# The second expert stage's shift and 1/std moved to VectorE on the down product, with W2 centred beforehand and expert numbers read in groups

### What does this kernel compute?

```python
xn = _layernorm(x, axis=-1)
...
logits = xt @ Wr + br
p = jax.nn.softmax(logits, axis=-1)
probs, idx = jax.lax.top_k(p, K)            # K = 2, E = 8, D = 128, F = 512
probs = probs / probs.sum(axis=-1, keepdims=True)
h = jnp.einsum('td,edf->etf', xt, W1) + b1[:, None, :]
h = _layernorm(jax.nn.relu(h), g1, be1)     # over F: (h - mu) * rsqrt(var + EPS) * g + b
y = jnp.einsum('etf,efd->etd', h, W2) + b2[:, None, :]
y = _layernorm(jax.nn.relu(y), g2, be2)     # over D
gate = (jax.nn.one_hot(idx, E, dtype=x.dtype) * probs[..., None]).sum(axis=1)
out = jnp.einsum('te,etd->td', gate, y)
```

### What was edited?

- The hidden rows go to TensorE as they leave the ReLU, not normalised. g1 * W2 has the mean over its 512 rows taken off (W2 is centred), so that the product needs no mean of the hidden row. VectorE multiplies the product by 1/std of the hidden row and adds the shift, in one instruction that reads PSUM. ScalarE's ReLU of the output then reads SBUF.
- ScalarE's 128x512 normalisation is gone, and a 128x128 one of the output rows is new, in place of two passes of GpSimd.
- The shift matmul is gone. The shift now stands in all 128 partitions, so b2 is loaded as a broadcast (512 KB in place of 4 KB), behind W1, b1 and the wait for the turned pairs. The folds make be1 @ W2 and g1 @ W2 (the mean) with their left operand broadcast to 128 columns: four folds of 16 matmuls in place of four of ten. VectorE adds two of them to b2, and ScalarE copies two as the mean.
- GpSimd takes the mean off W2 after it has multiplied by g1.
- Expert numbers are read for four tiles at once: eight numbers of a table on TensorE and on VectorE, four on GpSimd, without checks of bounds.
- VectorE waits at the end of the stage for GpSimd's last read of `yn`, which shares memory with `prT`.

```diff
         g2_rep, be2_rep = [raw1_all[:, n * E * D:(n + 1) * E * D].rearrange("p (e d) -> p e d", e=E) for n in range(2)]
-        shift_row = raw1_all[0:1, 2 * E * D:].rearrange("p (e d) -> p e d", e=E)
...
-        expert_f = sb("expert_f", [P, TILES1])
+        expert_w = sb("expert_w", [P, TILES1 + 4])
+        expert_f = expert_w[:, 1:TILES1 + 1]
+        quads1 = sb("quads1", [P, TILES1 // 4, 3, 4], I32)
...
-        b2_row = hT[0:1, :, :, :].rearrange("p a c t -> p (a c t)")
+        mean_rep = hT[:, :, :, :].rearrange("p a c t -> p (a c) t")
...
+        yn = prT[:, 0, 0:2 * D].rearrange("p (a d) -> p a d", a=2)
         hst = sb("hst", [P, 2, 2, 6])
...
+        hrs = sb("hrs", [P, 4, 2])
...
         def pe_hidden(pe, m, j, par):
-            pe.wait_ge(m.h, j + 1)
+            pe.wait_ge(m.h if m is M0 else m.relu, j + 1)
             pe.wait_ge(m.hte, j)
             for c in range(HC):
                 mm = nc.tensor.transpose(bank[4][:, bass.ts(c, P)], hh[:, par, bass.ts(c, P)], ident[:, :])
             mm.then_inc(m.ht, 1)
 
-        def pe_down(pe, m, j, par, weights, shift=None):
+        def pe_down(pe, m, j, par, weights):
             pe.wait_ge(m.hte, j + 1)
-            pe.wait_ge(m.ye if m is M0 else m.yr, j)
+            pe.wait_ge(m.ye if m is M0 else m.yz, j)
             for c in range(HC):
-                mm = nc.tensor.matmul(bank[5][:, 0:D], hT[:, par, c, :], weights(c), start=(c == 0),
-                                      stop=(c == HC - 1 and shift is None))
-            if shift is not None:
-                mm = nc.tensor.matmul(bank[5][:, 0:D], ones_f[:, :], shift, start=False, stop=True)
+                mm = nc.tensor.matmul(bank[5][:, 0:D], hT[:, par, c, :], weights(c), start=(c == 0), stop=(c == HC - 1))
...
+            j = first
+            while j < 4:
+                of(j, j)
                 j += 1
+            with eng.Fori(1, TILES1 // 4 - 1) as i:
+                for k in range(4):
+                    of(4 * i + k, k, i)
+            for j in range(TILES1 - 4, stop):
+                of(j, j)
 
         def ok1(j):
             return in_range(j, TILES1)
+
+        UP, OUT, BIAS = range(3)
+
+        def quads(eng, i, first):
+
+            loaded = nc.values_load_multi_w_load_instructions(
+                quads1[0:1, bass.ds(i, 1), first:first + 2, :].rearrange("p a w k -> p (a w k)"),
+                engines=[eng], min_val=0, max_val=E - 1,
+                skip_runtime_bounds_check_because=CLAMPED)[1]
+            return {first: loaded[0:4], first + 1: loaded[4:8]}
...
-                pe_down(pe, M1, j, par, lambda c: w2_w[:, bass.ds(e, 1), c, :].rearrange("p a d -> p (a d)"),
-                        shift_row[:, bass.ds(e, 1), :].rearrange("p a d -> p (a d)"))
-
-            def step(j, s, kind):
-
-                e_down = pe_expert(pe, expert1, j - 1, E - 1) if ok1(j - 1) else None
-                e_up = pe_expert(pe, expert1, j + 3, E - 1) if ok1(j + 3) else None
+                pe_down(pe, M1, j, par, lambda c: w2_w[:, bass.ds(e, 1), c, :].rearrange("p a d -> p (a d)"))
+
+            held = {}
+
+            def step(j, s, q, i):
+
                 if ok1(j):
                     pe_hidden(pe, M1, j, s)
+                    if q == 0:
+                        held.update(quads(PE_ENGINE, i, UP))
+                    e_up, e_down = held[UP][q], held[OUT][q]
+                else:
+                    e_down = pe_expert(pe, expert1, j - 1, E - 1) if ok1(j - 1) else None
+                    e_up = pe_expert(pe, expert1, j + 3, E - 1) if ok1(j + 3) else None
                 if ok1(j + 4):
                     rows(j + 4, s)
                 if ok1(j - 1):
...
-            def step(j, s, kind):
-                if not isinstance(j, int) or -1 <= j < TILES1 + 2:
-
-                    act.wait_ge(M1.var, j + 2)
-                    nc.scalar.activation(hsd[:, s, :], hmv[:, s, :, 1], ACT.Sqrt, bias=eps[:, :]).then_inc(M1.sd, 1)
+            def step(j, s, q, i):
                 if ok1(j):
                     act.wait_ge(M1.ht, j + 1)
                     if not isinstance(j, int) or j >= 2:
                         act.wait_ge(M1.dn, j - 1)
                     nc.scalar.activation(hT[:, s, :, :].rearrange("p c t -> p (c t)"), bank[4][:, :], ACT.Copy).then_inc(M1.hte, 1)
+                if not isinstance(j, int) or -1 <= j < TILES1 + 2:
+
+                    act.wait_ge(M1.var, j + 2)
+                    nc.scalar.activation(hsd[:, s, :], hmv[:, s, :, 1], ACT.Sqrt, bias=eps[:, :]).then_inc(M1.sd, 1)
                 if ok1(j + 2):
                     act.wait_ge(M1.add, j + 3)
+                    if not isinstance(j, int) or j >= 0:
+                        act.wait_ge(M1.ht, j + 1)
+                        act.wait_ge(M1.stat, j + 1)
                     nc.scalar.activation(hh[:, s, :], sg[:, s, :], ACT.Relu).then_inc(M1.relu, 1)
                 if ok1(j + 4):
                     act.wait_ge(M1.xt, j + 5)
                     if not isinstance(j, int) or j >= -2:
                         act.wait_ge(M1.u, j + 3)
                     nc.scalar.activation(xsT[:, s, :], bank[6][:, 0:P], ACT.Copy).then_inc(M1.xe, 1)
+                if ok1(j - 2):
+                    act.wait_ge(M1.sh, j - 1)
+                    if not isinstance(j, int) or j >= 4:
+                        act.wait_ge(M1.yg, j - 3)
+                    nc.scalar.activation(yn[:, s, :], yb[:, s, :], ACT.Identity, bias=hsh[:, s:s + 1],
+                                         scale=hrs[:, q, 1:2]).then_inc(M1.yn, 1)
                 if ok1(j - 1):
-                    act.wait_ge(M1.dn, j)
-                    if not isinstance(j, int) or j >= 3:
-                        act.wait_ge(M1.yg, j - 2)
-                    nc.scalar.activation(yb[:, 1 - s, :], bank[5][:, 0:D], ACT.Relu).then_inc(M1.yr, 1)
-                if ok1(j + 1):
-                    act.wait_ge(M1.sh, j + 2)
-                    v = hh[:, 1 - s, :]
-                    nc.scalar.activation(v, v, ACT.Identity, bias=hsh[:, s:s + 1], scale=hrs[:, s, 0:1]).then_inc(M1.h, 1)
+                    act.wait_ge(M1.yz, j)
+                    nc.scalar.activation(yb[:, 1 - s, :], yb[:, 1 - s, :], ACT.Relu).then_inc(M1.yr, 1)
             run1(act, step, -4, TILES1 + 2)
...
+            held = {}
+
+            def step(j, s, q, i):
                 h, y = ok1(j + 1), ok1(j - 2)
-
-                e = expert_of(dve, j + 2) if ok1(j + 2) else None
+                if not ok1(j):
+                    e = expert_of(dve, j + 2) if ok1(j + 2) else None
+                    e_out = expert_of(dve, j - 1) if ok1(j - 1) else None
                 if not isinstance(j, int) or -1 <= j < TILES1 + 2:
 
...
                     i1.then_inc(M1.stat, 1)
+                    if ok1(j):
+                        if q == 0:
+                            held.update(quads(DVE_ENGINE, i, OUT))
+                        e, e_out = held[BIAS][q], held[OUT][q]
                     dve.wait_ge(M1.stat, j + 2)
-                    if not isinstance(j, int) or j >= 4:
-                        dve.wait_ge(M1.yn, j - 3)
                     nc.vector.memset(turnstile[:, 2:3], 0.0)
...
                     dve.wait_ge(M1.sd, j + 2)
-                    nc.vector.reciprocal(hrs[:, s, :], hsd[:, s, :]).then_inc(M1.rst, 1)
+                    if not isinstance(j, int) or j >= 4:
+                        dve.wait_ge(M1.yn, j - 3)
+                    nc.vector.reciprocal(hrs[:, q, :], hsd[:, s, :]).then_inc(M1.rst, 1)
                     dve.wait_ge(M1.rst, j + 2)
-                if h:
-                    nc.vector.scalar_tensor_tensor(hsh[:, s:s + 1], hmv[:, s, 0, 0:1], -1.0, hrs[:, s, 0:1], ALU.mult,
+                if y:
+                    nc.vector.scalar_tensor_tensor(hsh[:, s:s + 1], hmv[:, s, 1, 0:1], -1.0, hrs[:, q, 1:2], ALU.mult,
                                                    ALU.mult).then_inc(M1.sh, 1)
+                if ok1(j - 1):
+                    dve.wait_ge(M1.dn, j)
+                    if not isinstance(j, int) or j >= 3:
+                        dve.wait_ge(M1.yn, j - 2)
+                    nc.vector.scalar_tensor_tensor(yb[:, 1 - s, :], bank[5][:, 0:D], hrs[:, (q + 2) % 4, 0:1],
+                                                   shift_rep[:, bass.ds(e_out, 1), :].rearrange("p a d -> p (a d)"),
+                                                   ALU.mult, ALU.add).then_inc(M1.yz, 1)
...
-            def step(j, s, kind):
-
-                e = expert_of(pool, j)
-                pool.wait_ge(M1.rst, j + 4)
-                v = yb[:, s, :]
-                nc.gpsimd.tensor_tensor(v, v, hmv[:, s, 1, 0:1].broadcast_to([P, D]), ALU.subtract).then_inc(M1.ym, 1)
-                pool.wait_ge(M1.ym, j + 1)
-                nc.gpsimd.tensor_tensor(v, v, hrs[:, s, 1:2].broadcast_to([P, D]), ALU.mult).then_inc(M1.yn, 1)
+            held = []
+
+            def step(j, s, q, i):
+
+                if q == 0:
```

(114 more changed lines are left out.)

### Where does the old version spend its time?

How to read it: one execution, slowest core, us unless ns; L and a number is a source line. 1 busy time by engine, 2 the same in 40 slices (tenths; PEclk the granted TensorE clock), 3 DMA queues, 4 the chain that set the end, 5 groups by cost and what they waited for, 6 DMA issues and landing times.

```text
span 725.1 us, 16632 instructions
## 1 busy us (share of the span) xinstructions
PE 670.7 (92%) x4556; PEld 434.1 (60%) x4557; DVE 505.3 (70%) x1852; ACT 436.7 (60%) x1165; POOL 219.8 (30%) x363
## 2 busy tenths in 40 slices
PE   3899999996898999999998899999989999999996
PEld 2666777665465565656564466666666565656563
DVE  5753555478558988787878566666647888787885
ACT  2422443364456667676766687787757676766754
POOL 1653000084170057400000155555557790000000
PEclk9999999999899999999999899999999999999999
DMA  8981111016500011100000011111101100000011
GB/s 264 294 238 41 38 44 43 26 42 184 237 1 1 2 33 52 42 0 0 0 0 0 28 43 43 40 40 43 30 26 53 52 8 0 0 0 0 1 30 30
DMA packets 47566, 37.18 MB, mean 51 GB/s; under 512 B 4833, under 2 KB 41505, under 8 KB 47394
## 3 DMA queue, kind: packets, MB, share of 16 engines
q1 hardware_dynamic: 44450, 30.34, 13.9%
q0 software_dynamic: 3072, 6.30, 2.9%
HBM read 24.30 MB, written 12.32 MB: 51 GB/s over the span
## 4 chain that ended last, share of the span: by engine, by line
PE 68%; DVE 11%; issue 7%; ACT 7%; POOL 3%; DMA 2%; SPq 1%; DVEq 0%; ACTq 0%; POOLq 0%
PE bank L440 9%; PE bank L669 8%; PE bank L390 7%; PE bank L344 6%; PE bank L403 6%; PE bank L662 5%; PE bank L866 4%; PE bank L363 4%; PE bank L453 3%; DVE prT L418 3%; PE bank L656 3%; PE bank L672 2%; PE bank L654 2%; ACT pr L510 2%; POOL xn L1296 2%
## 5 line engine op out<-in xcount | busy, mean ns | idle before, releaser
L510 ACT ACTIVATE pr<-sm,nmax 128x128 f32<-128x128 f32 (+3 forms) x272 | 149.9, 553 | 121.8 <-DVE nmax L565 121.2
L565 DVE CUSTOM_DVE_ANT_0 sm<-bank,maskw 128x128 f32<-128x128 f32 (+3 forms) x272 | 122.5, 487 | 12.9 <-issue 10.0
L403 PE MATMUL bank<-ident,pr 128*128 128x128 f32 x680 | 108.1, 284 | 16.8 <-DVE prT L418 6.9
L403 PEld LDWEIGHTS bank<-ident,pr 128*128 128x128 f32 x680 | 73.4, 141 | 62.4 <-DVE nmax L565 33.9
L576 DVE TENSOR_SCALAR pr<-pr,rinv 128x128 f32<-128x128 f32 (+3 forms) x272 | 103.0, 418 | 5.1
L390 PE MATMUL bank<-kT,qT 64*64 64x128 f32 (+3 forms) x1024 | 99.5, 459 | 0.0
L440 PE MATMUL bank<-prT,vv 128*64 128x128 f32 (+3 forms) x512 | 76.0, 439 | 0.0
L669 PE MATMUL bank<-wreg,hT 128*128 x496 | 66.1, 276 | 1.1 <-ACT ys L801 0.6
L440 PEld LDWEIGHTS bank<-prT,vv 128*64 128x64 f32 x512 | 35.5, 136 | 51.3 <-issue 46.7
L967 POOL TENSOR_TENSOR yb<-yb,hmv 128x128 f32<-128x128 f32 x40 | 16.0, 401 | 149.5 <-DVE hrs L953 149.3
L669 PEld LDWEIGHTS bank<-wreg,hT 128*128 128x128 f32 x496 | 60.2, 192 | 1.7 <-issue 1.5
(11 more groups left out here) (198 smaller groups left out, 1171.8 us busy)
## 6 DMA issues: line engine op xcount, KB each, us to landing
xs<-sorted SPq DMA_DIRECT2D x62, 64.0 KB, 1.7
made<-ys SPq DMA_DIRECT2D x62, 64.0 KB, 1.5
sorted<-zeros SPq DMA_DIRECT2D x1, 2560.0 KB, 15.8
wreg<-in_L_ffn_W_dram SPq DMA_DIRECT2D x1, 2048.0 KB, 10.2
wreg<-in_L_ffn_b_dram SPq DMA_DIRECT2D x1, 2048.0 KB, 14.7
wreg<-in_L_ffn_w_gate_dram SPq DMA_DIRECT2D x1, 1792.0 KB, 9.8
wreg<-in_L_ffn_w_up_dram SPq DMA_DIRECT2D x1, 1792.0 KB, 13.5
wreg<-in_L_ffn_w_down_dram SPq DMA_DIRECT2D x7, 256.0 KB, 6.5
```

The source lines that it names most:

```text
L403: mm = nc.tensor.transpose(bank[4 + g % 2][:, at:at + P], pr[:, par, h, q_off(qt) + kt * P:q_off(qt) + (kt + 1) * P], ident[:, :])
L510: nc.scalar.activation(pr[:, par, h, q_off(qt):q_off(qt) + n], sm[:, qt % 2, h, 0:n], ACT.Exp, bias=nmax[:, par, c:c + 1], scale=-1.0, acc ...
L565: nc.vector.tensor_tensor_reduce(sm[:, qt % 2, h, 0:n], scores_at(qt, h), maskw[:, T - n:T], A.scale, 3e38, ALU.add, ALU.min, nmax[:, par, ...
```

### What were the times without the change?

| | |
|---|---|
| median time | 727.69 us |
| profiled execution | 727.02 us, its span 725.1 us |
| busy share of the span | PE 92%, VectorE 70%, ScalarE 60%, GpSimd 30% |
| mean granted TensorE clock | 0.982 of full speed |
| chain that ended last | PE 68%, VectorE 11%, issue 7%, ScalarE 7% |
| layer 1's tile stage (404 to 526 us) | PE busy 118.14 of 122.00 us, VectorE 79.43, ScalarE 97.48, GpSimd 60.74 |
| first and last statistics of the 40 tiles' hidden rows aggregated (L941) | 404.3 and 526.8 us |
| four folds (L1419, L1420) | 179.97 to 203.4 us |

### What was expected?

TensorE was taken to set the second expert stage's pace. 727.7 - 14.4 (tiles) + 6.0 (b2) + 5.7 (folds) + 1.0 (stage end) = 726.0, put at 725.5 us as some stall may be made good; range 719.5 to 731.5.

### Faster or slower?

Change in run time: +0.76%.

The changed kernel takes 731.77 us (median of 7, 730.93 to 733.38) against 727.69 us before (median of 7, 726.36 to 728.61): a ratio of 1.0076, 95% interval 1.005 to 1.0101. It is slower by 4.1 us in the medians; the recorded ratio, which is not the quotient of these two medians, gives 0.76% of 727.7 us, 5.5 us.

What follows compares the result with a forecast made beforehand.

Steps and rivals of the forecast that it cites:

- The wait for b2: Head of layer 1: VectorE's first shift addition waits for b2, landing at 191.9 us, delaying its copy of v; +6.0 us.
- the longer folds: Head of layer 1: 16 matmuls per fold in place of 10; +5.7 us for folds two to four, first hidden.
- the tile stage with its end: Second expert stage: -14.4 us over 39 tile periods, against about +1 us at its end.
- what follows the folds: Layer 1 behind the folds, until the tile stage: the forecast had no term for it.
- Centring W2 on GpSimd lies in its idle time: Head of layer 1: GpSimd's subtractions of the mean from W2 were given no cost.
- 2.77 us for a tile with TensorE as the limit: Second expert stage: TensorE needs 2.73 us without the shift matmul, small gaps make 2.77 in place of 3.14.
- +1 us at the stage's end: End of the second expert stage: VectorE waits for GpSimd to read the last normalised tile, about +1 us.
- the two passes GpSimd lost: Second expert stage: removing GpSimd's two passes was said to be off the path, so no gain was counted.
- The rival of the forecast: Tile stage: VectorE-ScalarE loop holds a tile at 2.95 us, gain only 7.4 us, about 733 us; slower overall had 0.28.

### Why was the prediction wrong?

The forecast was 725.5 us, with a range of 719.5 to 731.5 and faster as the likeliest side. The kernel takes 731.77 us, slower than 727.69 us before.

**The main cause.** The tile stage gives back 14.9 us, but the head of layer 1 costs 18.8 us. The part of this that the forecast left out is GpSimd's centring of W2. Its eight 128x512 subtractions of 1.3 us hold up VectorE's normalisation of the probabilities, on which TensorE waits. Without them the kernel stands at 1.0004 of the time before (0.9986 to 1.0023) in place of 1.0076. That is 5.2 us, nearly the whole slowdown, which is 5.5 us by the same ratio and 4.1 us in the medians.

**The forecast term by term.** The wait for b2 was put at +6.0 us and came to +6.5; the longer folds at +5.7, measured +3.8; the tile stage with its end at -13.4, measured -14.9; what follows the folds at nothing, measured +8.5 us until the tile stage begins. The last is the one that turned the sign: 8.0 us of it were lost right behind the folds, and with the subtractions left out 1.5 us.

**"Centring W2 on GpSimd lies in its idle time": the step that failed.** The forecast gave the subtractions no cost at all. They do lie in GpSimd's idle time, and no engine waits for their result. But six normalisations by VectorE (two each of 128x256, 128x384 and 128x512) took 7.9 us beside them, and 2.25 us with the subtractions left out, 5.7 us more, in the chain of work that ended last. With the subtraction cut into 32 operations of 0.49 us, GpSimd worked longer (14.4 us for 10.4) and the six took 2.9 us; the kernel went to 1.0027. So the price goes with the length of one GpSimd operation, not with a shared rate. The Trainium skill, page "SBUF — State Buffer", section "Who interferes with whom", says that VectorE in a 2-port mode and GpSimd contend for one pair of ports, held for a whole instruction, and names `tensor_scalar` among the operations that can enter such a mode. The trace agrees: each of VectorE's held operations lasted 1.25 to 1.48 us, whatever its width, beside GpSimd operations of 1.28 to 1.44 us, and ended 0.15 us (256 columns), 0.21 us (384) or 0.28 us (512) behind the end of one. VectorE's masked maximum, which reads PSUM, kept its time there (0.68 us for 128x512).

The hold stood in the trace of the kernel before, where it could have been read. VectorE scales four 128x128 blocks of the normalised input there, in 1.11 us at 187.97 us. At 191.16 us, beside one 128x512 addition by GpSimd, the same four took 1.96 us, the first of them 1.19:

```profile
191.00 1.27 POOL L1335 TENSOR_TENSOR xn_parts<-xnT,xn_parts 128x512 fp32r<-128x512 f32 x1 [18.27 <-ACT xnT L1023]
191.16 1.19 DVE L1011 TENSOR_SCALAR xn<-resid,mv,rstd 128x128 f32<-128x128 f32 x1
```

**The clock behind it.** Behind that hold TensorE was busy for 0.97 us of the 4 us from 234 to 238 us, and for the next 8 us its granted clock was 0.50, 1.2 GHz, where the kernel before has 1.00 in the matching work (226 to 234 us). With the subtractions left out it stays at 1.00 there. The forecast used the low clock only in the folds. The Trainium skill, page "TensorE: Matmul & The Clock Gate", section "What's actually happening", says that the clock is set by how busy TensorE has been recently. These rows agree. But in the kernel without the subtractions and with half of b2 early the clock was 0.66 from 230 to 234 us and 0.50 from 234 to 238, with TensorE busy for 3.51 us of the 4 from 226 to 230 and for 2.19 of the next 4, while with only the subtractions left out it stayed at 1.00 behind 4 us in which TensorE was busy for 1.85. So such sums do not tell when the clock falls, and what the low clock has of the 5.2 us was not separated.

**The wait for b2: right in place and size.** The forecast read from g2's transfer that b2 would land at 191.9 us and cost 6.0 us. It landed at 192.5, VectorE's first copy of v, on which TensorE waits, came 6.5 us later than in the kernel before, and with half of b2 sent ahead of W1 and b1 the kernel took 6.5 us less.

**The folds: right in place, too large.** Forecast were 5.7 us for 16 matmuls in place of 10, with the first of the three at the low clock throughout. Measured were 3.8 us: VectorE's copy of v is 6.5 us late ahead of these three folds and 10.3 us late behind them. They took 4.35 us for the first, of which only a part ran at the low clock, and 3.84 for each of the others. The matmuls of these three folds grew from 9.4 to 12.0 us; the rest of the 3.8 us lies between them.

**The tile stage: near in sum by chance, with two terms off against each other.** The forecast had 2.77 us for a tile with TensorE as the limit, hence -14.4 us, and +1 us at the stage's end. A tile takes 2.83 us, and TensorE no longer sets it: the chain runs through VectorE and ScalarE, with 0.60 us in VectorE's queue at every fourth tile for the read of eight numbers. That is 39 x 0.31 = -12.3 us. The start and the end of the stage give 2.6 us more (14.9 - 12.3), where the forecast had a loss of 1. From the last aggregation to VectorE's next copy of v it was 12.1 us before and 8.5 us after. The forecast had said that the two passes GpSimd lost were not on the path. In the full stage they are not; at its end they stand once in the chain of the kernel before, with 0.82 us:

```profile
530.49 0.41 POOL yb L967
...
530.97 0.41 POOL yb L969
```

But the kernel before with only its shift matmul left out still has these passes, and there the same stretch is 9.0 us. So 3.1 of the 3.6 us come without moving them; what they cost by themselves is not shown. The rival of the forecast was that the loop between VectorE and ScalarE holds a tile at 2.95 us. That loop is what holds it, but at 2.83 us; that the rival's time, about 733 us, is near the measured one is chance.

**Where the stage's gain comes from.** The kernel before with only its shift matmul left out (and so without the shift) took 713.31 us, ratio 0.9824, 2.94 us for a tile: 12.8 us less than the kernel before, beside the 14.9 us of the whole change in this stage, and with no cost at the head. The changed kernel with its reads of expert numbers put back to one by one and checked took 763.45 us, ratio 1.0511, 3.65 us for a tile. So the changed kernel needs the cheaper reads: VectorE sets its pace and reads two numbers for each tile. Whether grouping them or dropping the checks is what helps was not separated, nor what either would do in the kernel before.

**What the head would be without its avoidable costs.** With the subtractions left out and half of b2 early the kernel took 719.55 us, ratio 0.9909. What is left of the head is then +8.2 us by VectorE's 4th copy of v: 0.9 us at the first copy, 3.9 us of folds behind it, and 3.4 us beside a stretch of low clock whose cause was not isolated.

### What carries over to other kernels?

Idle time on GpSimd is not free where VectorE works beside it: here VectorE's `tensor_scalar` operations from SBUF were held until a GpSimd operation ended. Look at what VectorE does in that stretch, and in the trace at hand whether such an operation already lasts longer beside GpSimd. If the work has to be there, cut it into short operations; here that gave back 3.6 us. When a value changes from one partition to all, follow its transfer in the queue, since the larger load may stand behind others that nobody waited for. And before an engine is given work because it has idle time between its instructions, ask what its queue does in that gap; checked reads of registers are hidden there until the gap is filled.

### What did the runs show of the hardware that was not expected?

- VectorE's operations beside GpSimd's 1.3 us ones had nearly one length for three widths: means of 1366, 1342 and 1386 ns for 256, 384 and 512 columns, against 350, 416 and 486 ns alone. They ended 0.15, 0.21 and 0.28 us behind the end of a GpSimd operation. Beside GpSimd operations of 488 ns they took 476, 517 and 586 ns.
- Two checked reads of a register left VectorE idle for 1.2 us at every tile, in a kernel where VectorE sets the pace. Eight unchecked reads in one group took 0.60 us of its queue at every fourth tile.
- A fold's matmuls with a left operand of 128 columns took no longer than those with one column, both at a granted clock of 1.00: 3.84 / 16 = 0.24 us, and 1.03 / 4 = 0.26 us before.
